# First attention: matmuls of scores and maxima widened from 50 and 48 to 64 and 62 rows with zeros

### Which function is being tuned?

```python
qkv = jnp.einsum('oc,bct->bot', qkv_w, normed) + qkv_b[None, :, None]
q, k, v = jnp.split(qkv, 3, axis=1)
...
weight = jnp.einsum('bct,bcs->bts', q, k)
weight = jax.nn.softmax(weight.astype(jnp.float32), axis=-1).astype(q.dtype)
a = jnp.einsum('bts,bcs->bct', weight, v).reshape(b, c, t)
out = jnp.einsum('oc,bct->bot', proj_w, xf + a) + proj_b[None, :, None]
```

### What does the change do?

Each half of a stack now has 62 rows for maxima (KB) and 64 for scores (KM). The rows of the negated maximum move from 48 and 49 to 62 and 63 of each half. Rows 48 to 61 are zero in q and one in k. Both stacks are set by memset from row 32 on, before the loads write rows 32 to 47: in the first stage for the first buffer, at the start of the attention for the second.

```diff
-KB = len(Q_PARTS) * CH
-KM = KB + 2
 PAIRS = HEADS // 2
 ROWS = C // 2
+KB = ROWS - 2
+KM = ROWS
...
-            sp.wait_ge(ones_set, 2)
+            sp.wait_ge(ones_set, 4)
...
-            for u in range(2):
-                pool.memset(stacks0[1][u * ROWS + 32:(u + 1) * ROWS], 1.0).then_inc(ones_set, 1)
-                pool.wait_ge(ones_set, u + 1)
+            for s in range(2):
+                for u in range(2):
+                    pool.memset(stacks0[s][u * ROWS + 32:(u + 1) * ROWS], float(s)).then_inc(ones_set, 1)
+                    pool.wait_ge(ones_set, 2 * s + u + 1)
...
-                sp.wait_ge(ones_set, 2)
+                sp.wait_ge(ones_set, 4)
...
-                for u in range(2):
-                    pool.memset(ks[1][u * ROWS + 32:(u + 1) * ROWS], 1.0).then_inc(ones_set, 1)
-                    pool.wait_ge(ones_set, u + 1)
+                for s, stack in enumerate((qs[1], ks[1])):
+                    for u in range(2):
+                        pool.memset(stack[u * ROWS + 32:(u + 1) * ROWS], float(s)).then_inc(ones_set, 1)
+                        pool.wait_ge(ones_set, 2 * s + u + 1)
```

### Where does the old version spend its time?

How to read it: one execution, slowest core, us unless ns; L and a number is a source line. 1 busy time by engine, 2 the same in 40 slices (tenths; PEclk the granted TensorE clock), 3 DMA queues, 4 the chain that set the end, 5 groups by cost and what they waited for, 6 DMA issues and landing times. The chain is left out here.

```text
span 2317.1 us, 40967 instructions
## 1 busy us (share of the span) xinstructions
PE 1979.6 (85%) x13306; PEld 1172.6 (51%) x13307; DVE 1415.7 (61%) x3146; ACT 1084.8 (47%) x1666; POOL 728.6 (31%) x845
## 2 busy tenths in 40 slices
PE   5869999999999999999679997998649994599994
PEld 2434343333333333333357776555436662499992
DVE  4768777878687878783326665771434666244444
ACT  4613665656565656567124443442115553244443
POOL 1120003333333333334425555000000667455551
PEclk9966896979697979798779999999979986799996
DMA  4944221223231313001333333321200142233326
GB/s 161 276 177 74 29 47 29 65 28 65 29 65 28 65 29 64 2 20 43 92 92 99 97 99 94 138 98 52 57 20 28 60 133 83 66 95 93 89 75 227
DMA packets 126334, 184.33 MB, mean 80 GB/s; under 512 B 43312, under 2 KB 87600, under 8 KB 123888
## 3 DMA queue, kind: packets, MB, share of 16 engines
q1 hardware_dynamic: 107760, 142.57, 24.3%
q0 software_dynamic: 18432, 39.88, 5.1%
HBM read 99.04 MB, written 73.20 MB: 74 GB/s over the span
## 5 line engine op out<-in xcount | busy, mean ns | idle before, releaser
L785 DVE TENSOR_REDUCE mx<-bank 128x1 f32<-128x512 f32 x1024 | 634.3, 684 | 115.7 <-PE bank L554 112.7
L730 ACT ACTIVATE P<-bank 128x1024 f32<-128x1024 f32 x512 | 496.5, 1021 | 372.3 <-PE bank L654 372.1
L554 PE MATMUL bank<-ks,qs 48*128 48x512 f32 x1024 | 441.8, 531 | 45.1 <-DVE mx L785 28.2
L654 PE MATMUL bank<-qs,ks 50*128 50x512 f32 x1024 | 366.0, 492 | 5.4 <-ACT P L730 5.3
L1296 POOL DMA_INDIRECT results<-yo,places x284 | 274.4, 966 | 282.4 <-DVE yo L1286 236.1
L654 PEld LDWEIGHTS bank<-qs,ks 50*128 50x128 f32 x1024 | 186.2, 215 | 308.5 <-ACT P L730 190.7
L636 PE MATMUL bank<-P,vt 128*32 128x512 f32 x2048 | 318.2, 698 | 0.8 <-ACT P L730 0.7
L554 PEld LDWEIGHTS bank<-ks,qs 48*128 48x128 f32 x1024 | 197.1, 218 | 175.9 <-DVE mx L785 175.0
L1212 PE MATMUL bank<-xt,up 128*128 128x256 f32 x1136 | 274.6, 385 | 3.2 <-DVE xt L1263 1.4
L2295 POOL DMA_INDIRECT dispatched<-planes,places x128 | 124.1, 970 | 419.7 <-DVE stats L2139 357.7
L1212 PEld LDWEIGHTS bank<-xt,up 128*128 128x128 f32 x1136 | 207.0, 192 | 30.3 <-issue 3.3
(11 more groups left out here) (294 smaller groups left out, 2517.8 us busy)
## 6 DMA issues: line engine op xcount, KB each, us to landing
xr<-dispatched SPq DMA_DIRECT2D x142, 130.0 KB
qk_parts<-parts SPq DMA_DIRECT2D x16, 1024.0 KB, 7.1
qs<-qk_parts SPq DMA_DIRECT2D x84, 128.0 KB
ks<-qk_parts SPq DMA_DIRECT2D x84, 128.0 KB
v_turned<-vt SPq DMA_DIRECT2D x8, 1024.0 KB, 5.3
vt<-v_turned SPq DMA_DIRECT2D x8, 1024.0 KB
bands<-results SPq DMA_DIRECT2D x32, 256.0 KB, 3.7
y<-results SPq DMA_DIRECT2D x32, 256.0 KB
```

The lines of the kernel that those rows point to most:

```text
L554: pe.matmul(bank[:, slot, :], qs[par][rows, pair, c * C:(c + 1) * C].bitcast(F32R), ks[par][rows, pair, half * HALF:(half + 1) * HALF].bit ...
L654: ins = pe.matmul(bank[:, 2 * pair + u, :], ks[par][rows_of, 2 * g + pair, s * C:(s + 1) * C].bitcast(F32R), qs[par][rows_of, 2 * g + pair ...
L730: act.activation(P[:, x % SLOTS, :], bank[:, 2 * pair:2 * pair + 2, :] .rearrange("p a t -> p (a t)"), ACT.Exp).then_inc(probs_ready, 1)
L785: dve.tensor_reduce(mx[:, row, half:half + 1], bank[:, slot, :], AX.X, ALU.max).then_inc(unit_freed, 1)
```

### What were the times without the change?

| What | Value |
|---|---|
| median time before | 2312.11 us |
| the profiled execution: time, span | 2318.96 us, 2317.1 us |
| first attention, from the first to the last score matmul | 199.7 to 1102.1 us |
| granted clock in 250:350, 350:450, 450:550, 550:650 | 0.93, 0.83, 0.88, 0.80 |
| granted clock in 650:750, 750:850, 850:950, 950:1050 | 0.88, 0.86, 0.86, 0.93 |
| busy in 650:750, of 100 us: TensorE, VectorE, ScalarE | 93.62, 76.22, 57.65 us |
| memset of k's rows in the first and the second stage on GpSimd | 7.07 us at 9.33 us, 7.07 us at 149.59 us |
| GpSimd's next work after these | at 45.28 us, at 192.41 us |

### Did it help?

New time over old: 0.976, so faster.

The kernel after takes 2257.99 us (2254.88 to 2258.16 in three runs) against 2312.11 us: a ratio of 0.976, with a 95% interval of 0.9737 to 0.9782, or 54 us less.

What follows compares the result with a forecast made beforehand. VectorE at full clock and TensorE at half clock were taken to bound the first attention by turns. Memsets and wider matmuls 0 us, sooner clock return 48 us less, from about 2312 us gave 2264 us, range 2228 to 2317 us.

Steps and rivals of the forecast that it cites:

- That filled rows count: TensorE's clock in the first attention: fuller array rows would bring it back sooner, 48 us less; chance of faster 0.50.
- VectorE and TensorE bound the attention by turns: First attention: VectorE sets the pace at full clock, 2.71 us a step; TensorE at half clock, 4.17 us.
- The memsets and the wider matmuls cost nothing: Added memsets on idle GpSimd, 0 us; matmuls of 62 or 64 rows cost what 48 or 50 do, 0 us.
- The clock returns sooner: First attention: after a fall TensorE's clock would leave half sooner than the some 22 us seen before.
- The falls remain: TensorE's clock would still fall as before, so only two thirds of the 72 us possible was counted.
- The rival that only occupied strips or streamed columns count: TensorE's clock in the first attention would not change: about 2312 us; chance of within 0.2% 0.35.
- the term: Saving from TensorE's clock returning to full sooner in the first attention: 48 us, two thirds of 72 us.
- The two thirds: Share counted of the 72 us that full clock from 250 to 1050 us would save: 48 us.

Runs made afterwards that it cites:

- 112: The kernel after with maxima put back to 48 rows, scores kept at 64: 2261.54 us, ratio 0.9767 to the kernel before.

### Why was the prediction right, point by point?

**The main cause.** The change makes the kernel 54 us faster because TensorE's clock comes back sooner after each fall in the first attention. From 250 to 1050 us the granted clock rose from a mean of 0.87 to 0.97, so the time at half clock fell from about 208 to about 48 us. That the rows of the matmuls do this is shown by runs that changed only row counts. With maxima of 34 instead of 48 rows, nothing padded, the kernel took 2421.8 us at a mean clock of 0.72, 4.7% more than the kernel before on the same chip. With scores and maxima of 52 and 50 rows it took 2283.2 us at about 0.92 (1.5% less), and with 56 and 54 rows 2266.8 us at about 0.965 (2.0% less). With the added memsets alone, at the old row counts, it took 2310.3 us (ratio 0.9989, 0.9955 to 1.0022).

**That filled rows count: a supposition that came true.** The prediction gave a gain a chance of 0.50. It drew on one stay at half clock with TensorE busy, which showed that busy time is not all that counts, but not that rows do; only the runs with other row counts showed that.

**VectorE and TensorE bound the attention by turns: held.** A step with four maxima takes 2.71 us at full clock, with 50 and 48 rows as with 64 and 62, about four reductions of 0.685 us. At half clock it takes 4.17 us, with 50 and 48 rows as with 50 and 34. The rows changed neither length.

**The memsets and the wider matmuls cost nothing: held.** The kernel with the added memsets and the old row counts took 2310.3 us, as before. The timeline of GpSimd in the kernel after shows how much room they have (columns: start, duration, line, operation, tile, shape, count, idle before and its releaser):

```profile
149.54 7.07 POOL L1062 MEMSET qs<- 32x4096 f32 x2 [9.50 <-POOLq L2327]
156.66 7.07 POOL L1062 MEMSET ks<- 32x4096 f32 x2
192.37 0.28 POOL L43 CAST nm_parts<-nmT 32x128 fp32r<-32x128 f32 x1 [28.64 <-DVE nmT L796]
```

GpSimd ends the second pair at 163.7 us and then idles for 28.64 us. As to the wider matmuls, the shortest score matmul lasts 383 ns with 64 rows and 386 ns with 50.

**The clock returns sooner: held. The falls remain: only in part.** Counted in windows of 0.5 us, 18 stays at half clock began between 250 and 1050 us before, of 11.0 us in the mean, and 12 between 250 us and the attention's end after, of 4.0 us. So a third of the falls went too, but most of the gain is in the shorter stays: 18 stays of 4.0 us would be 72 us at half, against 208 us before and 48 us after. Sorted by what TensorE did in the 4 us ahead, the stays show it too. Behind 2.2 to 2.6 us of work the clock of the kernel before stayed at half for 13.7 us twice, 10.2 us three times and 3.4 us once; after, for 3.4 us in all six cases. Behind the router's 128x8 matmuls, with TensorE busy, it stayed at half for 13.7 or 23.9 us in each of six passes before; in seven passes after, it did so for 3.4 us four times and for 10.2 us once, and twice it did not fall. Of six other falls before, one was left after. The kernel with 34-row maxima shows the same from the other side: from 610 to 690 us TensorE was busy 10.00 of every 10 us and the granted clock was 0.50 throughout.

The Trainium skill, TensorE: Matmul & The Clock Gate, section What's actually happening, says that the gate goes by how busy TensorE has been. With busy taken as the profile counts it, the falls behind 2.2 to 2.6 us of work in 4 us agree; those behind the router's matmuls do not, as TensorE was busy for 4.00 us of the 4 us ahead of each. The return differs as well: 80 us of full busy time at 0.50 show that being busy was not enough, and with more rows in the same matmuls the clock came back; there the measurement decides.

**The rival that only occupied strips or streamed columns count: refuted.** Scores and maxima of 50 and 48 rows occupy the same strips of 32 rows as those of 64 and 62 and stream the same 512 columns, and the time differs by 54 us. Full strips are not needed either: 56 and 54 rows, which fill no second strip, gave 2266.8 us. Nor need the added rows hold data: with zeros in both operands of the padded rows the kernel took 2255.9 us.

**The size: the term was 6 us too small.** The prediction let two thirds of 206 us at half clock go back to full, worth 48 us, and gave 2264 us; the medians show 54 us. Measured, (208 - 48) / 208 = 77% went back; at 1 - 2.71/4.17 = 0.35 saved on each that is 160 x 0.35 = 56 us. The 0.35 comes from steps with four maxima; over the whole attention from 200 us on, the time at half, added up in windows of 0.5 us, fell from 241 to 63 us and the traces show 59 us less, 0.33 on each. The two thirds were a guess, made because the falls would remain, that no row of before carried; more went back, as the stays shrank to about a third and some falls went too.

**What stayed open.** A pair is a score and a maximum, and its rows are the sum of both, of the array's 128. The gain is not even in them: by the ratios, four rows more per pair brought 1.5%, 12 more 2.0%, and 28 more 2.4%. The mean stay at half clock, in one trace of each kernel, was 41.2 us at 84 rows, 11.0 at 98, 6.8 at 102, 4.1 at 110, 5.6 at 112 and 4.0 at 126. From 110 rows on, most stays are 3.4 us, the shortest of all that began in the attention from 250 us on, so little is left to win; why so few rows do so much was not measured by itself. Whether the rows of the held operand or of the streamed one count can't be told apart here, as a matmul has the same number of both.

### What carries over to other kernels?

Where the granted clock stays at half although TensorE is busy, look at how many rows the matmuls fill: zero rows that cost no time may bring the clock back, and here 14 of them in each matmul were worth 2.4%. The reverse holds too: cutting a contraction from 48 to 34 rows, which reads like less work, cost 4.7%. Measure a step at either clock first: what the clock can give back is the difference of the two (here 4.17 against 2.71 us, where VectorE sets the pace at full clock).

### What did the runs show of the hardware that was not expected?

Rows full of zeros in both operands served the clock as well as rows with ones in one of them (2255.91 against 2257.99 us). And the effect was steep: between 84 and 102 rows per pair (those of a score and a maximum together) the mean granted clock went from 0.72 to 0.92 and the time from 2421.83 to 2283.19 us, while from 110 to 126 rows only 9 us more came. With more rows the clock also fell less often: of seven passes of the router's matmuls two went by at full clock, where each of the six before had been followed by a fall.
